# Padded operand chunks, row-wise early readings and three half-wise last fields in a DLRM tower

**Profile.** How to read it: one execution, slowest core, us unless ns; L and a number is a source line. 1 busy time by engine, 2 the same in 40 slices (tenths; PEclk the granted TensorE clock), 3 DMA queues, 4 the chain that set the end, 5 groups by cost and what they waited for, 6 DMA issues and landing times.

```text
span 479.3 us, 8643 instructions
## 1 busy us (share of the span) xinstructions
PE 455.1 (95%) x3304; PEld 230.1 (48%) x3304; DVE 345.6 (72%) x577; ACT 215.2 (45%) x314; POOL 311.0 (65%) x280
## 2 busy tenths in 40 slices
PE   3999999999999999999994989999999999999986
PEld 1555555555555455554552444345454554445444
DVE  5798677776667767667683406977988898989891
ACT  2222222222223221221210018877979788887872
POOL 4787778777777777788788777777777772000000
PEclk9999999999999999999998899879999999999998
DMA  5967666998688946699632436866867758780000
GB/s 165 278 188 218 176 176 162 163 243 218 179 203 136 275 119 176 124 218 174 191 87 64 95 84 155 175 153 131 179 152 172 147 113 150 131 139 10 0 3 0
DMA packets 64301, 70.94 MB, mean 148 GB/s; under 512 B 10072, under 2 KB 52262, under 8 KB 62436
## 3 DMA queue, kind: packets, MB, share of 16 engines
q1 hardware_dynamic: 54956, 55.68, 46.3%
q0 software_dynamic: 8704, 8.93, 9.5%
q10 hardware_dynamic: 600, 5.78, 7.8%
HBM read 49.56 MB, written 20.79 MB: 147 GB/s over the span
## 4 chain that ended last, share of the span: by engine, by line
POOL 42%; PE 34%; issue 12%; DVE 7%; DMA 4%; ACT 2%; ACTq 0%; DVEq 0%
POOL emb L411 42%; PE work L683 19%; DVE onehot L573 6%; PE hid L710 5%; PE work L654 3%; PE hid L703 2%; PE turn L666 2%; DMA moved<-rows_dram 2%; ACT onehot L456 1%; DMA emb<-tbl,idx 1%; DMA idx<-idx_of 1%; PE hid L697 1%; PE work L703 1%; PE work L719 1%; PE hid L729 0%
## 5 line engine op out<-in xcount | busy, mean ns | idle before, releaser
L411 POOL DMA_INDIRECT emb<-tbl,idx x272 | 310.3, 1141 | 87.5 <-issue 82.6
L654 PE MATMUL work<-onehot,parts 125*64 125x512 bf16 x2256 | 250.6, 382 | 0.0
L654 PEld LDWEIGHTS work<-onehot,parts 125*64 125x64 bf16 x2256 | 126.2, 110 | 116.0 <-issue 5.5
L573 DVE TENSOR_TENSOR onehot<-onehot 128x1024 f32<-128x1024 f32 x119 | 145.8, 1225 | 40.1 <-ACT onehot L456 28.8
L549 DVE TENSOR_SCALAR onehot<-ids_all,row_of 125x1024 bf16<-125x1024 f16 x384 | 156.7, 480 | 11.6 <-PE work L654 11.5
L456 ACT ACTIVATE onehot<-work 128x1024 f32<-128x1024 f32 x127 | 122.3, 1027 | 21.7 <-PE work L683 14.4
L683 PE MATMUL work<-moved,w_sb 39*128 39x512 f32 x512 | 125.2, 621 | 3.1 <-DMA moved<-rows_dram 1.9
L435 ACT COPY stage<-work 128x512 f32<-128x512 f32 x44 | 25.8, 587 | 195.4 <-PE work L654 195.4
L683 PEld LDWEIGHTS work<-moved,w_sb 39*128 39x128 f32 x512 | 46.6, 189 | 59.9 <-issue 48.1
L532 DVE TENSOR_TENSOR table<-table,parts 125x512 f32<-125x512 f32 (+1 forms) x22 | 16.3, 740 | 33.8 <-ACT parts L424 33.8
L537 DVE TENSOR_TENSOR parts<-table,parts 125x512 bf16<-125x512 f32 (+1 forms) x22 | 16.3, 740 | 31.9 <-ACT parts L429 28.9
(11 more groups left out here) (37 smaller groups left out, 62.0 us busy)
## 6 DMA issues: line engine op xcount, KB each, us to landing
rows_dram<-stage SPq DMA_DIRECT2D x44, 256.0 KB
ids_all<-ids_fp SPq DMA_DIRECT2D x21, 512.0 KB, 5.6
rows_dram<-turned_sb SPq DMA_DIRECT2D x32, 256.0 KB, 5.8
moved<-rows_dram SPq DMA_DIRECT2D x32, 256.0 KB
emb<-tbl,idx POOLq DMA_INDIRECT x272, 4.7
moved<-rows_dram ACTq DMA_DIRECT2D x8, 512.0 KB
table<-tbl SPq DMA_DIRECT2D x14, 224.0 KB
table<-tbl SPq DMA_DIRECT2D x8, 280.0 KB
```

Of the source, the lines that this page charges most:

```text
L411: nc.gpsimd.indirect_dma_start(emb[:, q % EMB_IN, f, h, :], None, tables[f][:], bass.IndirectOffsetOnAxis(ap=idx[:, 2 * q + h, f:f + 1], a ...
L573: nc.vector.tensor_tensor(whole, first, squares[:, n % SQ_IN, :], ALU.add).then_inc(added, 1)
L654: last = nc.tensor.matmul(work[E * h:E * (h + 1), u % 4, :], parts[:, k % TABLES_IN, part, c * E:(c + 1) * E], onehot[0:ROWS, n % RING, h ...
```

**Timings so far.**

- median of three runs: 487.98 us (483.22 to 489.31)
- profiled execution, its own time: 481.07 us
- its span: 479.3 us
- TensorE matmul busy: 455.1 us (95%)
- VectorE busy: 345.6 us (72%)
- GpSimd busy: 311.0 us (65%)
- ScalarE busy: 215.2 us (45%)
- SyncE's queue (q1): 54956 packets, 55.68 MB, 46.3% of 16 engines' span
- ScalarE's queue (q10): 600 packets, 5.78 MB, 7.8%

**Computes.**

```python
e = jnp.stack([tbl_0[ids[:, 0]], ..., tbl_38[ids[:, 38]]], axis=1)     # 2048 x 39 x 64
delta = jnp.einsum('uf,bfe->bue', inner_w, e)                         # 128 units
z = jnp.sum(delta * delta, axis=-1)
h = jnp.concatenate([z, dense_ctx], axis=1)                           # 128 + 16
h = jnp.maximum(h @ W_top1 + b_top1, 0.0)
h = jnp.maximum(h @ W_top2 + b_top2, 0.0)
y = h @ W_top3
```

**Patch.**

`moved` gets 16 bytes behind each chunk of 2 KB, so a chunk is no longer contiguous with the next and readings are cut at chunks. The six last one-hot units go half by half: three fields of g = 0, then three of g = 1. The early readings of pairs 0 and 1 take rows 16 to 21 one by one, each in the unit behind the one that made it or somewhat later. The split of the last table's third part moves in VectorE's order.

```diff
-EARLY_READS = {13: (0, "gathered"), 23: (1, "gathered"), 32: (0, "head"), 34: (1, "head"),
-               39: (0, "next"), 40: (1, "next"), 42: (0, "last"), 43: (1, "last")}
+EARLY_READS = {13: ((0, "gathered"),), 23: ((1, "gathered"),), 32: ((0, "head"),), 33: ((1, "head"),),
+               34: ((0, 16), (1, 16)), 36: ((0, 17), (1, 17)), 38: ((0, 18), (1, 18)), 39: ((0, 19), (1, 19)),
+               40: ((0, 20), (1, 20)), 41: ((0, 21), (1, 21))}
...
-    sequence = [(k, g) for k in range(S - 2) for g in range(2)] + [(S - 2, 0), (S - 1, 0), (S - 2, 1), (S - 1, 1)]
+    sequence = [(k, g) for k in range(S - 3) for g in range(2)] + [(k, g) for g in range(2) for k in range(S - 3, S)]
...
-        moved = sb("moved", [P, 2, E, P], F32)
+        moved = sb("moved", [P, 2, CHUNKS, BANK + PAD], F32)
...
         def read_rows(engine, q, f0, f1, done):
             for h in range(2):
-                to = moved[UP * h + f0:UP * h + f1, q % 2, :, :]
-                of = rows_dram[q, f0:f1, E * h:E * (h + 1), :]
-                runs = HEAD if f1 - f0 == 1 else RUNS
-                engine.dma_start(to.rearrange("f (a e) b -> f a (e b)", a=runs),
-                                 of.rearrange("f (a e) b -> f a (e b)", a=runs)).then_inc(done, 16)
+                engine.dma_start(moved[UP * h + f0:UP * h + f1, q % 2, :, 0:BANK],
+                                 rows_dram[q, f0:f1, E * h:E * (h + 1), :].rearrange("f (c e) b -> f c (e b)", e=CHUNK_E)
+                                 ).then_inc(done, 16)
...
             def load_quarter(q, r):
                 if r == 0:
-                    all_kept(sp, (UNITS - 1, UNITS - 2) if q >= QH else (UNITS - 3, UNITS - 4))
+                    all_kept(sp, (UNITS - 1, UNITS - 2, UNITS - 3) if q >= QH else (UNITS - 4, UNITS - 5))
...
-                            moved[UP * h + f0:UP * h + f1, q % 2, es, :].rearrange("f e b -> f (e b)"),
-                            rows_dram[q, f0:f1, E * h + es.start:E * h + es.stop, :].rearrange("f e b -> f (e b)")
+                            moved[UP * h + f0:UP * h + f1, q % 2, cs, 0:BANK],
+                            rows_dram[q, f0:f1, E * h:E * (h + 1), :].rearrange(
+                                "f (c e) b -> f c (e b)", e=CHUNK_E)[:, cs, :]
...
-                    elif what == "next":
-                        all_kept(act, (unit_at[S - 3, 0], unit_at[S - 4, 0]))
-                        read_rows(act, q, HEAD, S - 2, early_loaded[q])
                     else:
-                        all_kept(act, (unit_at[S - 2, 0], unit_at[S - 1, 0]))
-                        for f in (S - 2, S - 1):
-                            read_rows(act, q, f, f + 1, early_loaded[q])
+                        all_kept(act, (unit_at[what, 0],))
+                        read_rows(act, q, what, what + 1, early_loaded[q])
...
-                if g == 1 and k + 2 < S:
+                if g == 1 and k + 2 < S - 1:
                     split_low(k + 2)
+                if (k, g) == (S - 2, 0):
+                    split_low(S - 1)
...
-                                            moved[rows, q % 2, c * CHUNK_E:(c + 1) * CHUNK_E, :].rearrange(
-                                                "f e b -> f (e b)"), start=True, stop=True)
+                                            moved[rows, q % 2, c, 0:BANK], start=True, stop=True)
```

More of the change, by code:

```diff
@@ L29 @@
                      (4, 2): (7, 1), (4, 11): (7, 2), (5, 2): (7, 3), (5, 5): (7, 4)}
-STRAIGHT = ()
-EARLY_READS = {13: (0, "gathered"), 23: (1, "gathered"), 32: (0, "head"), 34: (1, "head"),
-               39: (0, "next"), 40: (1, "next"), 42: (0, "last"), 43: (1, "last")}
+EARLY_READS = {13: ((0, "gathered"),), 23: ((1, "gathered"),), 32: ((0, "head"),), 33: ((1, "head"),),
+               34: ((0, 16), (1, 16)), 36: ((0, 17), (1, 17)), 38: ((0, 18), (1, 18)), 39: ((0, 19), (1, 19)),
+               40: ((0, 20), (1, 20)), 41: ((0, 21), (1, 21))}
 LATE = (6, 7)
@@ L79, in dlrm_tower @@
     HEAD = 16
-    RUNS = 4
+    PAD = 4
     RING = 20
@@ L222, in reads_of @@
             return (whole > 0) + sum(len(fields_of(g)) for g in gs if len(fields_of(g)) < TURN)
-        EARLY_DMAS = 2 * (1 + 1 + 2 + reads_of(range(TURNS)))
+        EARLY_DMAS = 2 * (1 + S - HEAD + reads_of(range(TURNS)))
         def all_kept(engine, units):
@@ L301, in keep_turn @@
                 first = S + g * TURN
[L302 to L310, removed]
                 sp.dma_start(rows_dram[q, first:first + n, :, :].rearrange("f p b -> p f b"),
@@ L319, in load_quarter @@
                 sp.wait_ge(delta_ready, (q - 2) * CHUNKS + (r + 1) * CQ)
-                es = slice(r * E // QUARTERS, (r + 1) * E // QUARTERS)
+                cs = slice(r * CQ, (r + 1) * CQ)
                 top, cut = (S, 16) if q in LATE else (F, 32)
@@ L489, in _ @@
                     split_mid(k + 2)
-                if u in EARLY_READS:
-                    q, what = EARLY_READS[u]
+                for q, what in EARLY_READS.get(u, ()):
                     if what == "gathered":
@@ L676, in product @@
                 if q in LATE and c == 0:
-                    pe.wait_ge(late_loaded[q % 2], 16 * 2 * (
-                        sum(reads_of(gs) for p, gs in LATE_BEHIND_CHUNK.values() if p == q)
-                        + sum(len(fields_of(g)) for p, g in STRAIGHT if p == q)))
+                    pe.wait_ge(late_loaded[q % 2], 16 * 2 * sum(
+                        reads_of(gs) for p, gs in LATE_BEHIND_CHUNK.values() if p == q))
                 at_least(pe, squared, n - IN_WORK + 1)
```

**Effect.** Slower: a run takes 1.7% more time than it did.

The changed kernel takes 490.64 us in the median of 20 runs (481.77 to 498.02), beside 487.28 us for the kernel before (475.49 to 503.60, 20 runs). The ratio is 1.017 with a 95% interval of 1.009 to 1.025; ratios here weigh each kernel's fastest runs against the other's, and here the lowest times went from 475.49 to 481.77 us. The medians of all runs differ by 0.7% and the two ranges overlap almost wholly, so the loss is shown by the lower ends of the ranges and not by all runs. The profiled execution took 488.74 us with a span of 486.9 us, against a span of 479.3 us before.

What follows compares the result with a forecast made beforehand. TensorE was taken to set the pace where the change acts, with transfers almost never awaited. 487.98 us less 1.5 us for the wait for moved gave 486.5, less a little for gathers 486.0 us, range 481.0 to 489.5.

Steps and rivals of the forecast that it cites:

- The wait that the change should take away: Ahead of the first product: TensorE's one wait for moved, 1.9 us, goes as the last row is asked for one unit earlier.
- the forecast saving of 1.2 to 1.9 us: Ahead of the first product: the wait for moved goes, but TensorE still waits for the last unit's copy, 0.59 us long.
- The step that failed: Gathers ahead of a transpose: GpSimd issues them at its own pace, untouched by the change, so the 6.6 us wait stays.
- the step that smaller packets move only transfers nobody waits for: Product stage: TensorE is busy 24.00 of 24.00 us, and a quarter's reading has some 22 us until it is used.
- four pieces for one: Readings of moved: each 8 KB reading is cut into four 2 KB pieces.
- gathers that no longer queue behind 8 KB packets: Gathers on the DMA queues: a little less time, taking the sum from 486.5 to 486.0 us.
- crowded queues: DMA queues: 2 KB packets crowd them, for about 496 us; slower by over 2% had chance 0.04.
- the other half of that sentence: TensorE, in the slower case of about 496 us: the gather wait doubles and the clock falls longer behind it.

**Why the prediction was wrong.**

The prediction was 486.0 us (481.0 to 489.5), slightly faster; the kernel took 490.64 us, with a ratio of 1.017 (1.009 to 1.025) to 487.28 us before.

- The wait that the change should take away, 1.9 us for the first pair's last row, did go: a wait of 0.73 us is left in its place, and the first product begins 1.96 us earlier. That this meets the forecast saving of 1.2 to 1.9 us is partly luck, as the two traces also differ in TensorE's waits for gathers ahead of it (7.7 us before, 5.1 us after). By itself the new order was worth nothing measurable (488.66 us against 488.22 us, ratio 1.003, 0.998 to 1.008); in its trace TensorE waits longer for gathers (13.3 us in all) and the first product begins at 288.87 us, later than the 287.73 us before.
- The step that failed is that GpSimd issues the gathers "back to back at its own pace, which the change does not touch". It does touch it, by way of two engines. Behind unit 13, ScalarE was held 4.08 us for four issues in 2 KB pieces, where the same four issues had held it 1.86 us. The split of the next table came late, VectorE made up its one-hot blocks without a gap, and a gather took 3.46 us, until the run of blocks had ended; its neighbours took 0.94 to 1.68 us.
- So the step that smaller packets move only transfers nobody waits for failed too: true of the transfers, not of their issue. It also counted four pieces for one, and on ScalarE's queue it was sixteen: rows that went as one packet of 32 KB now go as 2 KB. **The main cause of the loss, as far as the runs show it, is the 2 KB readings as ScalarE issues them.** With the old order and nothing changed but the readings cut to 2 KB, the kernel took 493.22 us against 488.22 us, ratio 1.019 (1.010 to 1.028), and on that chip the new order alone lost nothing. That it is the issue and not the pieces rests on less. With the early readings in the same pieces, but issued by SyncE, the kernel took 482.62 us against 482.90 us, ratio 0.987 (0.982 to 0.993), on another chip and without ScalarE's version beside it. Holding ScalarE about as long with small readings, and leaving the pieces as they were, gave 1.012 (1.006 to 1.018) and the same blocked gather (4.26 us), though its median of all runs, 489.96 us, wasn't above the 492.43 us of the kernel before.
- The sum took off about 0.5 us for gathers that no longer queue behind 8 KB packets. No run shows that term: in the median a gather landed 5.4 us after its issue in the changed kernel and 4.7 us before, 4.1 us after it with the 2 KB readings alone and 3.7 us with the new order alone.
- The way in which it might end slower was named as crowded queues. The DMA engines' share hardly moved (47.4 and 7.0% for SyncE's and ScalarE's queue, against 46.3 and 7.8%), so the other half of that sentence, a longer gather wait with the clock low behind it, came without them: a wait of 4.93 us within the product stage, and a granted clock of 0.52 and 0.50 in the two windows from 300 to 324 us, where it had been 0.84 and 0.73.

Not settled: how much of it is chance of phase. Behind unit 13 a gather was blocked for 3.46 to 4.26 us in four of the six traces in which ScalarE was held there for 2.9 to 5.1 us, and in none of the five others. These four took 24.6 to 26.0 us from the 50th gather, which is ahead of the first early reading, to the 66th, and the other seven 22.1 to 23.4 us. So a hold can block a gather, but need not: holding ScalarE longest (5.1 us) let the gathers through, ratio 1.001 (0.992 to 1.010), and so did a hold of 3.89 us in the changed kernel with a third of the gathers left out. How a delay of 1.3 us in this stretch (24.64 us in the changed kernel, 23.38 us before) grows to the 7.6 us between the two spans is followed only in part. On a third chip the changed kernel's median, 492.38 us, equalled that of the kernel before, 492.43 us, and the whole change with SyncE issuing the early readings took 491.69 us, no gain that is shown; in its trace the gathers were late already before the first early reading.

On why a gather is held up by VectorE's blocks: the Trainium skill, in "SBUF — State Buffer", section "Who interferes with whom", says that VectorE in its two-port modes and GpSimd share a port pair and that whichever comes second is blocked fully for the length of the instruction. The trace agrees in part: the blocked gathers ended 0.11 to 0.13 us after the run of blocks, but they were held over a whole run of eight instructions of 0.41 us, and other gathers passed inside such a run in 0.97 to 1.32 us. Whether the blocks run in such a mode no run here shows.

**What to carry to other kernels.**

Cutting a reading finer costs the engine that issues it, not only the queue: look at what that engine does next and who waits for it, here casts that pace VectorE, whose runs of blocks pace GpSimd. Where two engines race for most of a kernel, a wait removed behind the race can be worth nothing until the race is won: with a third of the gathers left out the same change went from a loss to 475.67 us against 485.55 us. And a kernel with a spread of 6% from run to run wants a trace figure that is nearer to the mechanism than its time, counted from a point ahead of the change: here the time from the 50th gather to the 66th told more than when the 100th was issued. What the code asks of a transfer is not always what is sent, so count the packets of the queue in the trace.

**What the runs showed of the hardware.**

- With fewer gathers, a wait of 1.89 us ahead of the products was followed by TensorE's lower clock for about 40 us (granted clock 0.50, 0.50 and 0.61 in the windows from 284 to 324 us). The changed kernel with as few gathers and no such wait had 1.00, 0.85 and 0.72 there. From the first product to turn (6, 0) the one took 51.24 us and the other 39.38 us. But the wait alone doesn't decide it: the kernel before waited 1.85 us there, had 1.00, 0.84 and 0.73, and took 39.44 us.
- A gather issued into a run of eight of VectorE's one-hot blocks (3.25 us) passed in 0.97 to 1.32 us or, with few exceptions, ended 0.11 to 0.13 us behind the run; the longest took 3.46 and 4.26 us. In a run of thirty (12.16 us) one gather took 6.43 us before and 6.82 us after, and ended 0.9 us ahead of the run's end.
- Four issues of the same bytes held ScalarE 1.86 us when its rows went as packets of 32 KB, and 2.91 to 4.08 us in pieces of 2 KB (four traces); a reading of 64 bytes held it 0.33 to 0.45 us. The share of the DMA engines that this queue took hardly changed (7.8% before, 7.0% after).
